# A graph layer and a mixture of experts: the experts' second layer in plain float32

### What is the reference?

```python
H = jax.nn.gelu(xf @ W1 + b1, approximate=False)        # 8192 x 512
probs = jax.nn.softmax((H @ Wg + bg) / TEMP, axis=-1)   # 8192 x 8
assign = jnp.argmax(probs, axis=-1)
for e in range(Wd.shape[0]):                            # 8 experts, Wd[e] is 512 x 128
    y = H @ Wd[e] + bd[e]
    sel = (assign == e)[:, None]
    out = out + jnp.where(sel, probs[:, e:e + 1] * y, 0.0)
x = x + out
```

### What does the change do?

`wd` is loaded straight into wd2 in float32, and gelu's output hid2 and the bias bdb are multiplied as they are, with 128 columns each. The copies and subtractions that made wd2, bd2, hh, hl and pick0 go, with their semaphores; TensorE waits for gelu's own semaphore. `combine` has one operation per tile instead of two. The table of experts holds e * D instead of e * 2 * D.

```diff
-            sp.dma_start(wdraw[:], wd).then_inc(wd_in, 16)
+            sp.dma_start(wd2[:].rearrange("p k n -> p (k n)"), wd).then_inc(wd_in, 16)
...
             def hidden_hi(i, s):
                 act.wait_ge(h2_done, i + 1)
                 if not (isinstance(i, int) and i < 2):
-                    act.wait_ge(hl_done, i * 2 - 2)
+                    act.wait_ge(y_done, i - 1)
                 for h in range(KH):
                     act.activation(hid2[:, s, h, :], ps[:, H2B + 2 * s + h // 2, (h % 2) * 2 * P:(h % 2 + 1) * 2 * P],
                                    ACT.Gelu, bias=b1c[:, h:h + 1]).then_inc(gelu2_done, 1)
-                    if h == 2:
...
-                        act.copy(hh[:, s, 0:2, :], hid2[:, s, 0:2, :]).then_inc(hh_done, 1)
-                act.wait_ge(gelu2_done, i * KH + KH)
-                act.copy(hh[:, s, 2:4, :], hid2[:, s, 2:4, :]).then_inc(hh_done, 1)
...
-                    for k in range(KH):
-                        ks = slice(k * E, (k + 1) * E)
-                        act.copy(wd2[:, ks, 0, :], wdraw[:].rearrange("p (k d) -> p k d", d=D)[:, ks, :]).then_inc(wdh_done, 1)
...
-            def hidden_lo(i, s):
-                for j in range(2):
-                    js = slice(j * KH // 2, (j + 1) * KH // 2)
-                    dve.wait_ge(hh_done, i * 2 + (j + 1))
-                    nc.vector.tensor_tensor(hl[:, s, js, :], hid2[:, s, js, :], hh[:, s, js, :].bitcast(F32),
-                                            ALU.subtract).then_inc(hl_done, 1)
...
                 for t in range(2):
-                    last = nc.vector.scalar_tensor_tensor(out=half2[:, s, t, :], in0=ps[:, YB + s, t * 2 * D:t * 2 * D + D],
+                    last = nc.vector.scalar_tensor_tensor(out=o2[:, s, t, :], in0=ps[:, YB + s, t * D:(t + 1) * D],
                                                           scalar=rows2[:, k, t, D + 2:D + 3],
                                                           in1=rows2[:, k, t, 0:D], op0=ALU.mult, op1=ALU.add)
-                last.then_inc(half_done, 1)
-                dve.wait_ge(half_done, i + 1)
-                for t in range(2):
-                    last = nc.vector.scalar_tensor_tensor(out=o2[:, s, t, :],
...
-            def wd_lo(k):
...
-            hidden_lo(0, 0)
...
             def expert(i, s, es):
 
-                pe.wait_ge(hl_done, i * 2 + 1)
+                pe.wait_ge(gelu2_done, i * KH + KH // 2)
...
                 for t in range(2):
-                    e = es[t]
-                    both = ps[:, YB + s, t * 2 * D:(t + 1) * 2 * D]
-                    upper = ps[:, YB + s, t * 2 * D:t * 2 * D + D]
-                    ts = slice(t * P, (t + 1) * P)
-
+                    y = ps[:, YB + s, t * D:(t + 1) * D]
                     for k in range(KH):
                         if t == 0 and k == KH // 2:
-                            pe.wait_ge(hl_done, i * 2 + 2)
-                        wk = wd2[:, k * E:(k + 1) * E, :, :].rearrange("p e h d -> p (e h d)")
-                        nc.tensor.matmul(both, hh[:, s, k, ts], wk[:, bass.ds(e, 2 * D)], start=(k == 0), stop=False)
-                        nc.tensor.matmul(upper, hl[:, s, k, ts], wk[:, bass.ds(e, D)], start=False, stop=False)
-                    last = nc.tensor.matmul(both, pick0[:], bd2[:].rearrange("p e h d -> p (e h d)")[:, bass.ds(e, 2 * D)],
-                                            start=False, stop=True)
+                            pe.wait_ge(gelu2_done, i * KH + KH)
+                        last = nc.tensor.matmul(y, hid2[:, s, k, t * P:(t + 1) * P], wd2[:, k, bass.ds(es[t], D)],
+                                                start=(k == 0), stop=False)
+                    last = nc.tensor.matmul(y, cst[:, C_ROW0:C_ROW0 + P], bdb[:, bass.ds(es[t], D)], start=False, stop=True)
                 last.then_inc(y_done, 1)
```

More of the change, by code:

```diff
@@ L163, in bass_gnn_moe_kernel @@
         two = ctx
-        wdraw = sb("wdraw", [P, KH * E * D], F32, two)
+        wd2 = sb("wd2", [P, KH, E * D], F32, two)
         rows2 = sb("rows2", [P, RING, 2, ROW], F32, two)
@@ L168, in bass_gnn_moe_kernel @@
         fill = sb("fill", [P, RAW * G * BN - KH * E * D - RING * 2 * ROW - 4 * D], F32, two)
-        wd2 = sb("wd2", [P, KH * E, 2, D], F32R, two)
         bdb = sb("bdb", [P, E * D], F32, two)
@@ L173, in bass_gnn_moe_kernel @@
         hid2 = sb("hid2", [P, 2, KH, 2 * P], F32, two)
-        hh = sb("hh", [P, 2, KH, 2 * P], F32R, two)
-        hl = sb("hl", [P, 2, KH, 2 * P], F32R, two)
         ids = sb("ids", [P, 2, 2], U32, two)
-        bd2 = sb("bd2", [P, E, 2, D], F32R, two)
-        half2 = sb("half2", [P, 2, 2, D], F32, two)
-        pick0 = sb("pick0", [P, P], F32R, two)
         o2 = sb("o2", [P, 2, 2, D], F32, two)
@@ L201, in bass_gnn_moe_kernel @@
         early_done = sem("early_done")
-        wd_in, bd_in, wdh_done, wdl_done = sem("wd_in"), sem("bd_in"), sem("wdh_done"), sem("wdl_done")
+        wd_in, bd_in = sem("wd_in"), sem("bd_in")
         rows_in = [sem(f"rows_in{s}") for s in range(RING)]
         n2_done, t2_done, xh2_done, xl2_done = sem("n2_done"), sem("t2_done"), sem("xh2_done"), sem("xl2_done")
-        h2_done, gelu2_done, hh_done, hl_done = sem("h2_done"), sem("gelu2_done"), sem("hh_done"), sem("hl_done")
-        y_done, half_done, out_done = sem("y_done"), sem("half_done"), sem("out_done")
-        bdh_done, bdl_done, pick_in = sem("bdh_done"), sem("bdl_done"), sem("pick_in")
+        h2_done, gelu2_done = sem("h2_done"), sem("gelu2_done")
+        y_done, out_done = sem("y_done"), sem("out_done")
         o_done = [sem(f"o_done{s}") for s in range(RING)]
@@ L429, in hidden_hi @@
                                    ACT.Gelu, bias=b1c[:, h:h + 1]).then_inc(gelu2_done, 1)
-                    if h == 2:
-                        act.wait_ge(gelu2_done, i * KH + 2)
-                        if not (isinstance(i, int) and i < 2):
-                            act.wait_ge(y_done, i - 1)
-                        act.copy(hh[:, s, 0:2, :], hid2[:, s, 0:2, :]).then_inc(hh_done, 1)
-                act.wait_ge(gelu2_done, i * KH + KH)
-                act.copy(hh[:, s, 2:4, :], hid2[:, s, 2:4, :]).then_inc(hh_done, 1)
             for c in range(NC):
@@ L441, in _ @@
                     gate_copy(NB - 2)
-                if c == 2:
-                    act.wait_ge(wd_in, 16)
-                    for k in range(KH):
-                        ks = slice(k * E, (k + 1) * E)
-                        act.copy(wd2[:, ks, 0, :], wdraw[:].rearrange("p (k d) -> p k d", d=D)[:, ks, :]).then_inc(wdh_done, 1)
[L448 to L451, removed]
                 if c == 13:
@@ L685, in rows_of_tiles @@
                 nc.vector.tensor_copy(tab[:, 0, first:first + n], rj[:, 0:n])
-                then(nc.vector.tensor_scalar(ej[:, 0:n], ej[:, 0:n], float(E - 1), float(2 * D), ALU.min, ALU.mult))
+                then(nc.vector.tensor_scalar(ej[:, 0:n], ej[:, 0:n], float(E - 1), float(D), ALU.min, ALU.mult))
                 nc.vector.tensor_copy(tab[:, 1, first:first + n], ej[:, 0:n]).then_inc(done, 1)
@@ L750, in combine @@
                 for t in range(2):
-                    last = nc.vector.scalar_tensor_tensor(out=half2[:, s, t, :], in0=ps[:, YB + s, t * 2 * D:t * 2 * D + D],
+                    last = nc.vector.scalar_tensor_tensor(out=o2[:, s, t, :], in0=ps[:, YB + s, t * D:(t + 1) * D],
                                                           scalar=rows2[:, k, t, D + 2:D + 3],
                                                           in1=rows2[:, k, t, 0:D], op0=ALU.mult, op1=ALU.add)
-                last.then_inc(half_done, 1)
-                dve.wait_ge(half_done, i + 1)
-                for t in range(2):
-                    last = nc.vector.scalar_tensor_tensor(out=o2[:, s, t, :],
-                                                          in0=ps[:, YB + s, t * 2 * D + D:(t + 1) * 2 * D],
-                                                          scalar=rows2[:, k, t, D + 2:D + 3],
-                                                          in1=half2[:, s, t, :], op0=ALU.mult, op1=ALU.add)
                 last.then_inc(out_done, 1)
                 nc.vector.tensor_copy(ids[:, s, :], rows2[:, k, :, D + 3].bitcast(U32)).then_inc(o_done[k], 1)
-            def wd_lo(k):
[L766 to L769, removed]
             early_table(0)
@@ L778, in _ @@
                     early_table(2)
-                if c == 10:
-                    wd_lo(0)
                 if c == 11:
-                    wd_lo(1)
                     normalise2(0, 0, 32)
-                    wd_lo(2)
                 if c == 14:
@@ L787, in _, with steps2 @@
                     ln_lo2(0, 0)
[L788 to L791, removed]
             ln_lo2(1, 1)
             normalise2(2, 2, 32)
-            hidden_lo(0, 0)
             for c in range(11):
                 route(NB - 1, 1, c)
-            def steps2(i, r, k, c_ok=True, n_ok=True, t_ok=True, h_ok=True, ocount=None):
```

(14 more changed lines are left out.)

### Where does the old version spend its time?

The page is one execution under the profiler, slowest core; times in us unless marked ns, Lnnn a source line. Parts: engine busy times, 40 slices in busy tenths (PEclk is TensorE's granted clock), DMA queues, the critical chain, the costliest instruction groups (busy, mean ns, idle before and its releaser), DMA issues.

```text
span 1025.6 us, 17418 instructions
## 1 busy us (share of the span) xinstructions
PE 977.3 (95%) x5056; PEld 803.5 (78%) x5057; DVE 856.5 (84%) x1434; ACT 776.1 (76%) x1045; POOL 404.8 (39%) x446
## 2 busy tenths in 40 slices
PE   5889999999999999999999999999999996899994
PEld 3777787878787878778787878787878784899994
DVE  4778888888888888889898988888888886898894
ACT  6877787777777777777777777787878775677773
POOL 5773203242414241414141424242424245655554
PEclk9999999999999999999999999999999998999998
DMA  8666898999898989898989899998999982122220
GB/s 322 219 228 221 332 365 328 361 334 366 335 365 330 366 337 367 336 350 351 368 338 359 335 351 349 346 353 337 361 339 354 345 326 64 56 80 70 71 64 20
DMA packets 58960, 294.77 MB, mean 287 GB/s; under 512 B 8730, under 2 KB 19485, under 8 KB 26033
## 3 DMA queue, kind: packets, MB, share of 16 engines
q1 hardware_dynamic: 54432, 285.80, 75.1%
q0 software_dynamic: 4352, 8.53, 2.3%
q10 hardware_dynamic: 144, 0.07, 0.0%
HBM read 285.24 MB, written 9.65 MB: 288 GB/s over the span
## 4 chain that ended last, share of the span: by engine, by line
PE 72%; POOL 12%; DVE 7%; issue 3%; ACT 2%; DMA 2%; DVEq 0%; POOLq 0%; SPq 0%; ACTq 0%
PE ps L918 21%; PE ps L920 21%; PE ps L919 21%; PE ps L1055 4%; POOL ms L844 3%; POOL rs L856 2%; DVE lo L479 2%; DVE st L486 2%; POOL md L845 2%; POOL md L848 1%; POOL vs L846 1%; PE ps L1056 1%; ACT hi L323 1%; PE ps L1057 1%; PE ps L936 1%
## 5 line engine op out<-in xcount | busy, mean ns | idle before, releaser
L479 DVE TENSOR_TENSOR lo<-raw,hi 128x1024 fp32r<-128x1024 f32 x512 | 613.1, 1223 | 66.3 <-ACT hi L323 44.7
L323 ACT CAST hi<-raw 128x1024 fp32r<-128x1024 f32 x512 | 532.8, 1053 | 148.6 <-PE ps L920 141.9
L918 PE MATMUL ps<-hi,zh 128*128 128x512 f32 x1024 | 408.1, 399 | 10.2 <-DVE lo L479 9.7
L920 PE MATMUL ps<-hi,zl 128*128 128x512 f32 x1024 | 399.8, 390 | 0.0
L919 PE MATMUL ps<-lo,zh 128*128 128x512 f32 x1024 | 399.0, 390 | 0.0
L918 PEld LDWEIGHTS ps<-hi,zh 128*128 128x128 f32 x1024 | 192.2, 188 | 72.5 <-DVE lo L479 19.5
L920 PEld LDWEIGHTS ps<-hi,zl 128*128 128x128 f32 x1024 | 192.2, 188 | 41.4
L919 PEld LDWEIGHTS ps<-lo,zh 128*128 128x128 f32 x1024 | 192.5, 188 | 37.0
L844 POOL TENSOR_TENSOR ms<-st 128x4 f32<-128x4 f32 x32 | 36.1, 1127 | 335.2 <-DVE st L486 331.2
L869 POOL DMA_INDIRECT buckets<-rows,slot x64 | 68.8, 1074 | 164.5 <-DVE slot L628 148.7
L860 POOL TENSOR_TENSOR ex<-cst,df 128x32 f32<-128x32 f32 x16 | 99.7, 6228 | 49.5 <-DVE df L595 49.5
(11 more groups left out here) (116 smaller groups left out, 918.6 us busy)
## 6 DMA issues: line engine op xcount, KB each, us to landing
raw<-in_adj SPq DMA_DIRECT2D x256, 1024.0 KB, 5.5
xg<-in_x SPq DMA_DIRECT2D x32, 256.0 KB, 4.8
rows<-buckets SPq DMA_DIRECT2D x72, 66.0 KB
wdraw<-in_wd SPq DMA_DIRECT2D x1, 2048.0 KB, 10.7
out<-o,ids POOLq DMA_INDIRECT x72
buckets<-rows,slot POOLq DMA_INDIRECT x64, 5.0
buckets<-padrows SPq DMA_DIRECT2D x9, 66.0 KB, 1.8
bdb<-in_bd SPq DMA_DIRECT2D x1, 512.0 KB, 3.4
```

What stands on the lines that cost most here:

```text
L323: act.copy(hi[:, j % HL, :], raw[:, c % RAW, h, :]).then_inc(hi_done, 1)
L479: nc.vector.tensor_tensor(lo[:, j % HL, :], raw[:, c % RAW, h, :], hi[:, j % HL, :].bitcast(F32), ALU.subtract).then_inc(lo_done, 1)
L918: nc.tensor.matmul(dst, ah, bh, start=start, stop=False)
L920: return nc.tensor.matmul(dst, al, bh, start=False, stop=stop)
```

### How fast was the old version?

| | |
|---|---|
| device time, median of 3 | 1026.29 us (1025.5 to 1026.71) |
| the profiled execution's own time | 1027.39 us |
| its span | 1025.6 us |
| TensorE, VectorE, ScalarE, GpSimd busy | 977.3, 856.5, 776.1, 404.8 us |
| graph layer, to about | 849 us |
| last stage, first expert multiplication to the end | 873 to 1025.6 us |
| L434 and L436, casts of gelu's output, after 870 us | 33 each, 637 and 621 ns |
| L741, its low part, after 870 us | 66, 684 ns |
| L751 and L757, the two combining operations, after 870 us | 62 each, 344 and 347 ns |

### Faster or slower?

Run time went down by 0.57%.

The changed kernel takes 1020.63 us (median of 4, 1019.96 to 1020.97), the kernel before beside it 1026.50 us: ratio 0.9943, 95% interval 0.9925 to 0.996, so 5.9 us faster (4.1 to 7.7). The prediction was 1029 us, slower.

A forecast was written before the change was run, and what follows sets the result against it. The prediction took TensorE to set the time in the last stage with its 36 pairs of tiles. Its terms summed as 8.3 - 4.4 - 1.2 = +2.7 us, so 1029 us, range 1021.5 to 1037.

The forecast's parts named there:

- Casts, subtractions and the second combining operation: Last stage, 36 pairs of tiles: their removal from ScalarE and VectorE, which have slack there, gives nothing.
- Float32 multiplications: TensorE, second layer of the last stage: a pair takes 2.3 us instead of 2.07, 8.3 us more over 36 pairs.
- Holds ahead of the stage: Before the last stage: 1.9 us from VectorE's weight split and 2.5 us from the delayed gate's sums go, together 4.4 us.
- The end: End of the kernel: two combining steps lose 0.6 us each, 1.2 us saved.
- The strongest way to the other side: Last stage: float32 records at column time, 0.107 us, add only 2 us, so 1022.7 us; faster overall was given 0.28.

### Why was the prediction wrong?

The prediction forecast 1029 us, slower; measured were 1020.63 us against 1026.50, 5.9 us faster. The main cause is that the change takes away the split of gelu's output, ScalarE's copies and VectorE's subtractions in every one of the last stage's 36 pairs of tiles: with that split alone put back into the changed kernel it took 1027.27 us, 6.6 us more, the whole gain. The price of plain float32 on TensorE, measured by itself in the kernel before, is 4.0 us (1030.17 us), so the rest of the change gives 9.5 us.

- **"Casts, subtractions and the second combining operation leave ScalarE and VectorE, which have slack there and give nothing": this step failed.** It was read from 950 to 1000 us, where VectorE was busy for 44.6 of 50 us and TensorE full. The stage starts otherwise. From 873 to 903 us TensorE was idle for 3.4 us and VectorE busy for 26.4 of 30, since in the first pairs its queue also holds the routing of the last block and the table of the late tiles. Pairs took 4.4 to 4.9 us there and not 3.74. After the change they take 3.88 us from the third on. What the stage takes beyond 36 pairs at their steady pace fell from 8.3 to 1.3 us, 7 us against which the sum had only the 2.5 us of the gate's sums, as a delay ahead of the stage. The section "Architectural detail: the array is 16× 32×32, not 1× 128×128" of the page "TensorE: Matmul & The Clock Gate" of the Trainium skill calls VectorE's queue strict first in, first out; the traces agree: with the split put back, the gate's sums could have started at 869.41 us and started at 871.98, behind a subtraction for whose input VectorE stood idle for 3.19 us.
- **How the split cost 6.6 us.** Little of it was TensorE's wait for the subtraction's result: with the same work done but not waited for, the changed kernel still took 1025.7 us, 5.1 us more. Two fifths to half is one place in VectorE's order. The first subtraction waited for ScalarE with the gate's sums of the last block behind it, and so delayed GpSimd's exponentials, scatters and first stores, for which combining operations then waited. In the kernel before, the chain that ended last runs through just these (exponentials at 874.74 us, 5.47 us long, a store at 888.25, 2.64 us, then the subtractions); after the change it runs through TensorE there. With the sums moved ahead of that subtraction the kernel with the split took 1024.58 us: 2.7 of 6.6 us back, by the ratios to the kernel before 3.5 of 6.9. The exponentials are then no longer in that chain, though scatters and stores are (7.7% and 6.6% of it from 865 to 900 us). The rest was not separated into the split's work in the early pairs and its waits, nor ScalarE's copies from VectorE's subtractions, which were only put back together.
- **Float32 multiplications, +8.3 us: right sign, too large.** A record of 128 columns takes 0.112 us, not the 0.115 us assumed from weight loads, and a pair went from 3.74 to 3.88 us, so 36 pairs cost 5.0 us more. In the kernel before with this part alone (1030.17 us), 4.0 us showed, since the early pairs waited for VectorE anyway: the first six stood 5.57 to 4.24 us apart with and without it. "FP8 and Floating Point Precision", section TensorE Precision Notes, of the Trainium skill says that true float32 takes four passes through the array. The times here fit that, though the profile shows two records for each: 0.224 us for 128 columns are 1.75 ns a column, against about 0.12 us for 256 columns in fp32r, 0.47 ns a column: 3.7 times.
- **Holds ahead of the stage, -4.4 us: right in kind, not additive.** They were 1.9 us for the split of weights and 2.5 us for the gate's sums behind the first subtraction, and both went; but from the graph layer's end to the stage's first multiplication the change gave only 2.6 us. The first measured 1.3 us (1.9 by the ratios) when put back into the changed kernel, and 2.1 us when taken out of the kernel that had TensorE's part alone. The second, moved alone in the kernel before, gave 1.6 us. It was judged as a hold ahead of the stage only, not as the head of the chain to the stores.
- **The end, two second combining steps fewer, -1.2 us: seen as -1.3 us, but only in part for the reason given.** From TensorE's end to the span's end it was 13.0 us before and 11.7 after. With float32 on TensorE and two combining operations it was 12.4 us, so the second operations can account for at most 0.7 us of the 1.3.
- **The strongest way to the other side** was float32 records at their column time, 1022.7 us. The records took 0.112 us, between that 0.107 and the 0.115 assumed. But even with the measured 5.0 us in place of 8.3 the sum would have been -0.6, about 1025.7 us; the 5 us from there to 1020.63 lie for the most part in the early pairs, which the sum did not look at.

The order in which parts go matters. Taking one part after the other out of the kernel with float32 on TensorE alone (1030.17 us), the weights' split gives 2.1 us, the second combining operation 0.8 us (not clear of the spread), and the split of gelu's output 6.6 us. What the combining operation gives where that split is already gone was not measured. And of the two profiled spans' difference, 7.5 us, 1.5 us lies in the graph layer. In ten kernels, each profiled once with the same graph layer, it ended between 847.5 and 849.1 us, earliest in the two without the split of gelu's output (847.5 and 847.6). Of the 1.5 us, 1.2 are there already at 70 us (the same multiplications start at 69.24 us before and 68.00 after), long before that split's first operation. Why is open.

### What carries over to other kernels?

Read slack from every part of a stage, above all from its start, where the queues still hold work of the stage before; an average or a steady stretch hides it. Where an engine works in order, ask of each operation not only what it costs but what stands behind it while it waits, and follow that to stores and buffers: subtractions ahead of the gate's sums cost 2.7 us, and subtractions put too early in each pair cost 26. A change that makes the bounding engine slower can still gain if it takes work and waits out of the engine that feeds it, so price both sides by themselves.

### What did the runs show that was not expected?

In the steady part a plain float32 multiplication of 128 columns takes 0.224 us, and the two in fp32r that it replaces, 256 and 128 columns, 0.23 us together; there the two ways cost the same. What makes the pair longer, by these spacings, is the bias: one multiplication of 0.224 us a tile against one of about 0.115 us in fp32r. Twice in a pair that is 0.22 us, less 0.05 us for the eight others: 0.17 us by these estimates, where 0.14 us was measured.

A wait can cost more than its length. In the changed kernel with the split of gelu's output done but not waited for, TensorE stood idle for 2.84 us before 890.79 us. The view of stages for 890 to 895 us (the last three figures are the granted clock, the DMA share and GB/s):

```profile
890.00:895.00 5.00, 4.21 (x23) 4.22 (x24) 4.86 (x16) 0.96 (x2) 2.18 (x2) 0.66 0.24 67
```

The granted clock is 0.66 on average here, so that a part of the stretch ran at the lower of its two levels, 1.2 GHz; the eight records at its start took 1.97 us instead of 1.06. That kernel's times spread over 3.8 us (1024.68 to 1028.48), while the kernel with the split waited for and the gate's sums first stayed within 0.5 us. Whether the clock makes that spread was not shown, as each kernel has one trace.
